# A gated RWKV-6 layer with an FFN: levels, states and output by head pair in 64x64 tiles

## The edit

Heads are taken in two pairs. A level, the diagonal and the product with the states are made of 64x64 tiles: the 64 channels of a head pair are the rows, the 64 tokens of a block the columns, and the two pairs write to different PSUM banks. Rx and Sx hold two heads per channel in place of four. All of back_ps is one level's result, so a level waits for the selection of the level before. The output stage goes by head pair or half of the channels over all 512 tokens, where it went by half of the tokens. The scaling of K by the decay goes from GpSimd to VectorE. The steps on each engine stand in another order, and the loads of xps are issued earlier.

```diff
@@ -329,11 +331,14 @@
                 sp.dma_start(xres[:, :, :], x_tok[j]).then_inc(xres_loaded, 16)
 
             def stack(n, p, _):
-
-                sp.wait_ge(xpl_ready, n)
-                wait(sp, sg_ready, p)
+                held(sp, n)
+                used = held(sp, NMU * p)
+                wait(sp, mus_psum, used)
+                sp.wait_ge(xph_ready, n)
                 for row, k in enumerate((MR, MK, MV, MG)):
                     for q in range(4):
+                        if row == 0 and q == 2:
+                            sp.wait_ge(xpl_ready, n)
                         part = (xph, xph, xpl, xpl)[q]
                         sp.dma_start(xps[R * q:R * q + R, k, :], part[R * row:R * row + R, :])\
                             .then_inc(xps_loaded[k], 16)
...
                 last.then_inc(rx_ready, 1)
 
-            def mix_tanh(n, p, _):
+            def xpw_tanhs(n, p, _):
...
             pool.memset(Sx[:, :, :, :], 0.0)
             pool.memset(xnT[:, :, 0:1], 0.0)
             pool.memset(minus_half[:, :], -0.5).then_inc(zeros_ready, 1)
-            def k_step(n, p, _, l):
-
-                m = 1 << l
-                pool.wait_ge(lev_psum, L * p + l + 1)
-                if l:
-                    pool.wait_ge(k_upd, L * p + l)
-                    pool.wait_ge(D_ready, L * p + l)
-                else:
-                    pool.wait_ge(rk_taken, n)
-                    pool.wait_ge(d_ready, n)
-                early = blocks(RK[:, 1, :], 0, m)
...
@@ -764,8 +766,7 @@
                 dve.wait_ge(sel_done if l else diag_done, before)
                 dve.wait_ge(lev_psum, made)
                 dst = PT[:, :, :].rearrange("p g (b two m) -> p g b two m", two=2, m=m)[:, :, :, 1, :]
-                col = (l % 2) * BANK
-                src = back_ps[:, col:col + CH * HALF].rearrange("p (g b m) -> p g b m", g=CH, m=m)
+                src = back_ps[:, :].rearrange("p (g x) -> p g x", x=Q)[:, :, 0:HALF].rearrange("p g (b m) -> p g b m", m=m)
                 msk = masks_s[:, l, :].rearrange("p (b m) -> p b m", m=m).unsqueeze(1)\
                     .to_broadcast([P, CH, HALF // m, m])
                 dve.copy_predicated(dst, msk, src).then_inc(sel_done, 1)
@@ -782,6 +783,19 @@
                     dve.wait_ge(d_ready, n)
                 late = blocks(RK[:, 0, :], 1, m)
                 dve.tensor_tensor(late, late, decay_of(l, 0), ALU.mult).then_inc(r_upd, 1)
+
+            def k_step(n, p, _, l):
+
+                m = 1 << l
+                dve.wait_ge(lev_psum, L * p + l + 1)
+                if l:
+                    dve.wait_ge(k_upd, L * p + l)
+                    dve.wait_ge(D_ready, L * p + l)
+                else:
+                    dve.wait_ge(rk_taken, n)
+                    dve.wait_ge(d_ready, n)
+                early = blocks(RK[:, 1, :], 0, m)
+                dve.tensor_tensor(early, early, decay_of(l, 1), ALU.mult).then_inc(k_upd, 1)
 
...
             def body(A, F, K):
-                do(mix, F, 0)
-                do(r_step, K, 1)
-                do(select, K, 0)
-                do(mix, F, 1)
-                do(r_step, K, 2)
-                do(select, K, 1)
-                do(r_step, K, 3)
-                do(decays, K, range(4, 7))
-                do(split_w, F)
-                do(mix, F, 2)
-                do(select, K, 2)
-                do(r_step, K, 4)
+                do(z_silu, K)
+                do(select, K, 4)
+                do(mix, F, 3)
+                do(k_step, K, 4)
+                do(select, K, 5)
+                do(k_step, K, 5)
+                do(r_step, K, 5)
                 do(ln_stats_step, later(A))
-                do(select, K, 3)
-                do(mix, F, 3)
-                do(r_step, K, 5)
-                do(select, K, 4)
-                do(select, K, 5)
-                do(z_silu, K)
                 do(mix, F, 4)
                 do(states, K)
+                do(spread, K)
                 do(ln_apply, later(A))
                 do(decays, F, range(1, 4))
+                do(bonus_in, F)
                 do(o_variance, K, 0)
+                do(take, F)
                 do(o_variance, K, 1)
-                do(take, F)
+                do(o_normalise, K, 0)
                 do(o_normalise, K, 1)
-                do(o_normalise, K, 0)
                 do(shift, later(A))
+                do(o_gate, K, 0)
                 do(o_gate, K, 1)
-                do(o_gate, K, 0)
+                do(first_mix, later(A))
                 do(g_silu, F)
+                do(s_gate, K, 1)
                 do(y0_low, later(A))
-                do(r_step, F, 0)
-                do(s_gate, K, 1)
                 do(s_gate, K, 0)
                 do(residual, K, 1)
+                do(split_xpw, A)
                 do(residual, K, 0)
-                do(split_xpw, A)
                 do(split_xp, A)
+                do(r_step, F, 0)
                 do(diagonal_out, F)
+                do(mix, A, 0)
+                do(r_step, F, 1)
+                do(select, F, 0)
+                do(k_step, F, 0)
+                do(r_step, F, 2)
+                do(mix, A, 1)
+                do(k_step, F, 1)
+                do(select, F, 1)
+                do(r_step, F, 3)
+                do(select, F, 2)
+                do(k_step, F, 2)
+                do(mix, A, 2)
+                do(decays, F, range(4, 7))
+                do(r_step, F, 4)
+                do(split_w, A)
+                do(k_step, F, 3)
+                do(select, F, 3)
 
             rows(dve, body)
...
+            back_groups = back_ps[:, :].rearrange("p (g x) -> p g x", x=Q)
+
             def diagonal(n, p, _):
+                pe.wait_ge(setup_dve, 1)
                 pe.wait_ge(zd_ready, n)
-                wait(pe, out_ready[0], p)
-                for c in range(C):
-                    last = mm(back_ps[:, c * NH:(c + 1) * NH], [(zd[:, c * P:(c + 1) * P], ones_s[:, :])])
+                for b in range(2):
+                    wait(pe, out_ready[b], p)
+                for i in range(NQ):
+                    c, j = i // 2, i % 2
+                    for hp in range(2):
+                        pair, col = slice(hp * Q, (hp + 1) * Q), hp * BANK + c * HP
+                        last = mm(back_ps[j * Q:(j + 1) * Q, col:col + HP],
+                                  [(zd[pair, i * Q:(i + 1) * Q], ones_s[pair, hp * HP:(hp + 1) * HP])])
                 last.then_inc(diag_psum, 1)
 
             def level(n, p, _, l):
-                pe.wait_ge(rx_ready, L * p + l + 1)
+                expanded = held(pe, L * p + l + 1)
+                done = held(pe, L * p + l)
+                pe.wait_ge(setup_dve, 1)
+                pe.wait_ge(rx_ready, expanded)
                 if l:
-                    pe.wait_ge(k_upd, L * p + l)
+                    pe.wait_ge(k_upd, done)
+                    pe.wait_ge(sel_done, done)
                 else:
                     pe.wait_ge(rk_taken, n)
                     pe.wait_ge(p0_ready, n)
-                if l < 2:
-                    wait(pe, out_ready[l], p)
-                else:
-                    pe.wait_ge(sel_done, L * p + l - 1)
                 for i in range(NQ):
                     c, j = i // 2, i % 2
-                    col = (l % 2) * BANK + c * NH * HALF
-                    last = mm(back_ps[j * Q:(j + 1) * Q, col:col + NH * HALF],
-                              [(RK[:, 1, i * Q:(i + 1) * Q],
-                                Rx[:, l % 2, i * NH * HALF:(i + 1) * NH * HALF])])
+                    for hp in range(2):
+                        pair, g = slice(hp * Q, (hp + 1) * Q), hp * C * HP + c * HP
+                        last = mm(back_groups[j * Q:(j + 1) * Q, g:g + HP, 0:HALF],
+                                  [(RK[pair, 1, i * Q:(i + 1) * Q],
+                                    Rx[pair, l % 2, i * HP * HALF:(i + 1) * HP * HALF])])
                 last.then_inc(lev_psum, 1)
 
             def k_transpose(n, p, _):
                 pe.wait_ge(k_upd, L * n)
-                pe.wait_ge(sel_done, L * n - 1)
+                pe.wait_ge(sel_done, L * n)
                 for c in range(C):
                     last = pe.transpose(back_ps[:, c * P:(c + 1) * P], RK[:, 1, c * P:(c + 1) * P],
                                         ident_s[:, :])
@@ -1087,54 +1119,58 @@
...
-            def attend(n, p, _, b):
-
+            def attend_states(n, p, _):
+
+                done = held(pe, L * n)
+                pe.wait_ge(setup_dve, 1)
                 pe.wait_ge(sx_ready, n)
-                pe.wait_ge(r_upd, L * n)
-                chunks = range(b * HC, (b + 1) * HC)
-                begun = [False, False]
-                for c in chunks:
-                    for j in range(2):
-                        i = 2 * c + j
-                        if i:
-                            mm(back_ps[j * Q:(j + 1) * Q, c * VD:(c + 1) * VD],
```

(154 more changed lines are left out.)

58 lines of the change are left out of this document (22 added, 36 removed).

## The program it belongs to

```python
xn = layernorm(x)
delta = shift(xn) - xn
xp = tanh((xn + delta*mu0) @ W_x0.T)                  # five ranks of 32
mu_r, mu_w, mu_k, mu_v, mu_g = xp @ W_x2 + x_bias
r = (xn + delta*mu_r) @ W_r.T                         # k, v, g alike
w = -exp(tanh((xn + delta*mu_w) @ W_w1.T) @ W_w2.T + b_w2)
# per head, token after token:
o_t = r_t @ (S + u * outer(k_t, v_t))
S   = exp(w_t)[:, None] * S + outer(k_t, v_t)
s = (groupnorm(o) * gn_w + gn_b) * silu(g) @ W_o.T
f = gelu(xn @ binarize(w1).T + b1) @ binarize(w2).T + b2
out = x + s * silu(f)
```

## Baseline

| | before |
|---|---|
| time, median of 3 runs | 920.83 us (920.45 to 924.23) |
| the profiled execution: its time, its span | 919.21 us, 917.4 us |
| TensorE busy (PE) | 834.9 us, 91% |
| VectorE busy (DVE) | 683.5 us, 74% |
| ScalarE busy (ACT) | 645.5 us, 70% |
| GpSimd busy (POOL) | 533.8 us, 58% |
| levels on TensorE, 1536 instructions | 109.5 us |
| selections on VectorE, 96 | 87.1 us, 907 ns each |
| granted TensorE clock, mean | 0.98 of full speed |

### Profiler output for the unedited kernel

One profiled execution on the slowest core, in us unless ns is written; L12 is line 12 of the kernel. 1 busy time (PEld: TensorE's weight loads), 2 busy tenths in 40 slices (PEclk: granted clock), 3 DMA queues, 4 the chain that ended last, 5 costly groups with the idle time before them and its releaser, 6 DMA issues. The chain is left out here.

```text
span 917.4 us, 19328 instructions
## 1 busy us (share of the span) xinstructions
PE 834.9 (91%) x6496; PEld 497.9 (54%) x6496; DVE 683.5 (74%) x1237; ACT 645.5 (70%) x1078; POOL 533.8 (58%) x392
## 2 busy tenths in 40 slices
PE   0478999999999999999999999999999999999755
PEld 0125565656556465656556565655656555655544
DVE  2746878877787887878787887778687787877543
ACT  1658868586878868586877868687886858687521
POOL 2164847666574857657584757657485766757211
PEclk9999999999999999999999999999999999999957
DMA  8010202020110202011110202011020202011100
GB/s 314 0 47 8 63 1 94 1 90 2 39 53 24 67 0 92 0 50 42 33 59 0 91 0 91 0 41 50 27 64 0 91 0 65 26 36 34 46 2 24
DMA packets 41112, 40.54 MB, mean 44 GB/s; under 512 B 6401, under 2 KB 39937, under 8 KB 40577
## 3 DMA queue, kind: packets, MB, share of 16 engines
q1 hardware_dynamic: 40512, 36.05, 12.3%
q10 hardware_dynamic: 576, 4.19, 1.1%
HBM read 23.45 MB, written 8.39 MB: 35 GB/s over the span
## 5 line engine op out<-in xcount | busy, mean ns | idle before, releaser
L557 POOL TENSOR_TENSOR hl<-hf,hh 128x512 f16<-128x512 f32 x128 | 168.3, 1319 | 114.5 <-ACT hf L385 114.2
L400 ACT ACTIVATE Rx<-RK 32x256 f32<-32x256 f32 x384 | 160.6, 418 | 27.1 <-DVE RK L784 17.2
L566 POOL TENSOR_TENSOR yy<-yt,xnT 128x1024 f32<-128x1024 f32 x80 | 163.9, 2049 | 4.4 <-DVE yt L706 2.4
L706 DVE SCALAR_TENSOR_TENSOR yt<-front_ps,xb_s,delta 128x512 f32<-128x512 f32 x160 | 112.8, 746 | 66.0 <-PE front_ps L937 64.3
L385 ACT ACTIVATE hh<-hid_ps,b_s,alpha 128x512 f16<-128x512 f32 x128 | 100.0, 781 | 46.9 <-PE hid_ps L937 25.1
L937 PEld LDWEIGHTS back_ps<-Rx,RK 128*64 128x64 f32 x1536 | 86.2, 141 | 57.9 <-issue 50.3
L937 PE MATMUL back_ps<-Rx,RK 128*64 128x128 f32 x1536 | 109.5, 286 | 7.3 <-issue 5.1
L937 PE MATMUL hid_ps<-xh,sign 128*128 128x512 f16 x256 | 98.2, 384 | 16.6 <-POOL Rx L602 15.9
L594 POOL TENSOR_TENSOR rs<-ss,minus_half 128x8 f32<-128x8 f32 x32 | 58.6, 1831 | 74.4 <-DVE ss L812 74.4
L385 ACT ACTIVATE hf<-hid_ps,b_s,alpha 128x512 f32<-128x512 f32 x128 | 99.7, 779 | 0.0
L937 PE MATMUL ffn_ps<-hh,sign 128*128 128x512 f16 x256 | 97.6, 381 | 1.0 <-POOL hl L557 1.0
(11 more groups left out here) (122 smaller groups left out, 1612.9 us busy)
## 6 DMA issues: line engine op xcount, KB each, us to landing
xt<-in_x SPq DMA_DIRECT2D x16, 512.0 KB, 3.7
xres<-in_x SPq DMA_DIRECT2D x16, 512.0 KB, 4.2
out_y<-xres SPq DMA_DIRECT2D x16, 512.0 KB, 2.8
xps<-xph SPq DMA_DIRECT2D x128, 32.0 KB, 1.8
xps<-xpl SPq DMA_DIRECT2D x128, 32.0 KB, 1.8
w_stage<-in_w_rows ACTq DMA_DIRECT2D x1, 1024.0 KB, 6.0
yt<-in_w_rows ACTq DMA_DIRECT2D x1, 1024.0 KB, 8.4
Rx<-in_w_cols ACTq DMA_DIRECT2D x1, 1024.0 KB, 10.7
```

The costliest lines, as they stand in the source:

```text
L400: last = act.activation(dst, src, ACT.Copy)
L557: pool.tensor_tensor(hl[:, m % 2, :], hf[:, m % 2, :], hh[:, m % 2, :], ALU.subtract)\
L566: pool.tensor_tensor(yy[:, o % 2, :].rearrange("p (a t) -> p a t", a=HB), yt[:, o % 2, :].rearrange("p (a t) -> p a t", a=HB), xnT[:, :, 1 ...
L706: last = dve.scalar_tensor_tensor(yt[:, o % 2, a * T:(a + 1) * T], front_ps[:, a * T:(a + 1) * T], xb_s[:, a, k:k + 1], delta[:, a, :], AL ...
```

## Timing with the edit

The kernel now needs 1.1% less time.

| | before | after |
|---|---|---|
| time, median | 920.86 us (920.45 to 924.23) | 911.61 us (910.69 to 913.11) |
| ratio, 95% interval | | 0.9893 (0.9865 to 0.9922) |
| span of the profiled execution | 917.4 us | 908.9 us |
| one row in the middle of the run | 52.26 us | 51.72 us, three times 52.95 |

The account below looks back on a forecast made before the run. TensorE was taken to bound the kernel: 5.0 us less work a row, 1.9 us more waiting, so rows of 49.2 us instead of 52.3. Over 16 rows that takes 50 us off 921, giving 870 us, range 846 to 898.

Parts of the forecast that it names:

- TensorE bounds the kernel: Between 300 and 700 us TensorE is busy 391.3 of 400 us, VectorE 320.0, ScalarE 302.4, GpSimd 258.5.
- 1.9 in waits: TensorE waits some 1.9 us a row more, for VectorE working in fixed order and levels waiting for the preceding selection.
- the size of the saving: TensorE's work per batch row: levels 3.5 us, product with the states 1.2, diagonal 0.3, together 5.0 us less.
- a level put at 0.5 us: Each of six levels falls from 1.09 to 0.5 us, at the state update's 16 ns an instruction, saving 3.5 us.
- The product with the states, put at 0.9 us: All 28 instructions at 128 columns in four tiles, at twice 16 ns each, take 0.9 us, saving 1.2 us.
- the diagonal saves its 0.3: TensorE's diagonal in the new tiles may give 0.3 us a row.
- The price of VectorE: Six scalings of K moved from GpSimd add 3.6 us, bringing VectorE to 45.4 us a row, 96% of the floor.
- The single result buffer: Each level waits for the preceding level's selection, 907 ns; priced with K's scaling on VectorE at 1.9 us a row.
- The path to a slower kernel: VectorE's queue idles TensorE 2 us at each of three levels: 1.0 us a row more, about 937 us; slower 0.09.

## Review

### Why the prediction was wrong

**The main cause.** The prediction said 870 us: TensorE bounds the kernel, loses 5.0 us of work a row of the batch and gives back 1.9 in waits, 3.1 us less. The kernel takes 911.6 us. A row takes 51.72 us in place of 52.26, 0.54 less: TensorE lost 3.05 us of busy time (51.10 to 48.05) and waits 2.5 us more (1.17 to 3.67). Of the 3.05 us, 2.6 lie in the stretch from the low-rank product to the transposes of K, where the six levels stand. That stretch took 24.99 us and takes 24.91: what TensorE saved there became waiting (idle 0.26 us before, 2.77 now). All but 0.02 us of the waiting ends with a step of VectorE. Up to level 2 the chain that ended last stands in VectorE's queue for 9.4 of 11.4 us, with one expansion of ScalarE between. In the other stretch TensorE held the row before and after, and there all of its 0.47 us came through.

**The step that failed** is the size of the saving, above all a level put at 0.5 us that takes 0.69, and behind it the step that let nearly all of a saving come through. By the prediction's own sum the saving was too large by 1.95 us a row and the waits too small by 0.6, together the 2.6 us a row that it missed. With the measured saving and its own waits, the same sum gives about 903 us; with its own saving and the measured waits about 881 us. The sum also took for granted that what TensorE saves shortens the row, but for the 1.9 us of waits that it priced. In the stretch of the levels 0.1 of 2.6 us did.

**The size of the saving.** A level was put at 0.5 us, from 56 instructions of another tile shape (64x32) in 0.88 us. It takes 0.69 us, 22 ns per instruction in place of 16: six levels save 2.4 us where 3.5 were expected. The product with the states, put at 0.9 us, takes 1.09 (two groups of 1.08 before), and the diagonal saves its 0.3 (0.95 to 0.64). Most of the rest of the shortfall is in the way that busy time is counted: an FFN product counts 0.38 us, but in a run of them the next starts after 0.22 (555.98 and 556.19 us), so a new wait behind one leaves 0.16 us more in TensorE's busy time; the five new waits add some 0.7 us in this way. The diagonal, 32 instructions in the same 64x64 tiles with 2 columns instead of 64, takes 0.64 us: between 2 and 64 columns the columns hardly count here, the instructions do, and their number had doubled.

**That TensorE bounds the kernel** was right for the row as a whole (391.3 of 400 us busy) and hid how close the others were in one part of it. ScalarE's 75% is an average of 21.66 of 24.99 us in the stretch of the levels and 18.05 of 27.28 in the rest; in the changed kernel it is busy 22.81 of 24.91 us of that stretch and VectorE 21.91, against TensorE's 22.14. The prediction looked at busy shares over 400 us, and neither at the shares nor at the chain of steps in the stretch. The Trainium skill says in "Perfetto Trace Analysis", section Optimization Strategy, that a kernel can have several regimes and that the most-contended engine changes from one to the next. The trace agrees: by busy time it is ScalarE in the stretch of the levels of the changed kernel (22.81 of 24.91 us) and TensorE in the rest (25.91 of 26.81).

**The price of VectorE** was about right and put in the wrong place. Its busy time is 44.8 us a row, close to the 45.4 forecast, and TensorE's new waits do end with it, but taking work off it doesn't bring them back. With K's scaling back on GpSimd the kernel takes 912.4 us, as with it on VectorE, and VectorE is still busy 44.2 us a row, for its scalings of R are then longer. With 2.2 us a row less for it to select in the stretch of the levels, or 2.4 us less behind them, the time falls by 6 us of 907 either way. With 3.4 us less in the stretch (18.5 for 21.9 us), GpSimd's work there nearly halved and one mix moved forward, the stretch is 0.3 us shorter: TensorE's longest wait is then for ScalarE's tanh, 1.40 us. With K's scaling on GpSimd and that mix moved it is for a sum on GpSimd, 0.74 us. So other chains, through ScalarE and through GpSimd, are nearly as long as the one through VectorE's queue.

**The single result buffer** is the part that the forecast named (each level waits for the selection before it) and priced, together with the scaling, at 1.9 us a row. The kernel before with that wait alone took 1059.0 us, and the new tiles in the old order 1053.0 us. In both TensorE waits 7 to 8 us a row for selections ahead of three levels, and part of its work falls to the lower clock: in the kernel before with that wait rows of 63.7 and 59.25 us alternate in the middle of the run, with the same idle time, 8.1 us. With the new tiles the idle time there is 9.5 to 10.6 us a row, so in the old order too what the tiles saved became waiting. The new order, with the earlier loads of xps, takes this back: 141 us of it. In the changed kernel it is only once, for 0.33 us, that TensorE waits for a selection last.

**The path to a slower kernel** that the forecast gave (2 us of idle time at each of three levels, 937 us) is what happens without the new order, with 1.7 to 3.4 us at each of three levels. In the changed kernel the same kind of wait is there, but small.

**The clock.** Three rows between 60 and 840 us take 52.95 us. In the one looked at, the product with W_w1 takes 3.32 us in place of 1.98, with a granted clock of 0.59 between 506 and 509 us (full speed is 2.4 GHz, the lower level 1.2), right behind waits of 0.95 and 0.76 us. The same waits in the other rows are not followed by the lower clock. A long row takes 1.23 us more, 3.7 us in all. In the kernel with GpSimd's sums cut to an eighth these rows are missing and the time is 907.0 us. That kernel has as much idle time in a row, 3.67 us, so what sets the lower clock off stays open. With K's scaling on GpSimd every third row is a long one of 53.07 us.

**What stays open.** Which engine would let the stretch shrink isn't shown. ScalarE is busy 22.7 to 23.0 us of it in every kernel built on the new tiles and order, while VectorE goes from 18.5 to 21.9 and GpSimd from 8.7 to 18.7, and that speaks for ScalarE as a second limit; but no run shortened ScalarE's own work, and in the changed kernel the chain that ended last passes through it for 1.9 us only. How much more the row would have fallen with levels of 0.5 us isn't shown either. Part of the 911.6 us is the order of steps alone: with K's scaling on GpSimd and one mix moved ahead of R's scaling the kernel takes 899.9 us, its rows are 51.37 us and none is at the lower clock.

### What to carry to other kernels

Before pricing a saving on the busiest engine, cut the period at the places where the work changes character, and read in each piece every engine's busy time and the steps that hand work over: an engine with 75% over the whole may have 87% in the very piece that gets shorter, and there 2.6 us of saved work made the piece 0.1 us shorter. Take the time of a new tile shape as a range if the nearest row has another shape: 16 ns an instruction became 22. When tiles spread one result over all banks, look first at what was overlapped across those banks; that wait, with the clock that it cost, made 15% until the order was rebuilt around it. When three engines run in fixed order and all are over 80% busy in a stretch, taking work off one of them mostly moves the wait (2 us less work gave 0.2 us a row here), while the order of steps is worth a trial of its own: one step moved gained 12.6 us in one kernel and nothing in another.

### What the hardware showed that was not expected

- A VectorE operation with both inputs in SBUF waits while a sum of GpSimd runs. R's and K's scalings (128x256) take 0.42 us alone and 1.1 us beside a sum on GpSimd. With that sum cut, K's scaling at level 0 takes 0.45 us, and at level 1 it takes 1.37 us: it starts at 452.58 us and ends at 453.95, and GpSimd's `h_low`, 1.16 us long, runs at that time. The mixes, which read PSUM, keep 0.75 us throughout. It goes the other way too: a sum of GpSimd that takes 2.18 us elsewhere takes 2.98 when it starts at 567.87 us, while VectorE runs the gate's product (both inputs in SBUF, 567.41 to 568.99). The Trainium skill says in "SBUF — State Buffer", section Who interferes with whom, that a VectorE instruction with two SBUF inputs contends with a GpSimd instruction that reads SBUF, and that this contention is an exclusive lock on the ports that the two share; the trace agrees.
- The predicated copy of the same 128x512 elements takes 1.3 us at levels 0 and 1 and 0.70 at levels 2 to 5, whatever GpSimd does. Its inner runs there are 1 and 2 elements long.
- 32 float32 instructions in 64x64 tiles take 0.64 us with 2 columns and 0.69 with 64; 28 with 128 columns take 1.09.
- Waits of 0.95 and 0.76 us, 0.69 us of work apart, are followed by a lower granted clock (0.59 over 3 us) in one row of four and not in the others. Behind them the product with W_w1 took 3.32 us in place of 1.98.
